# Top-k selection in a graph and mixture-of-depths block: ranks counted tile by tile in place of a digit search at the end

### What is the reference?

```python
xn = layernorm(x)
x = x + gnn(xn, edges) + mix(xn)
xn2 = layernorm(x)
w = xn2 @ wr + br                              # one weight per node
_, idx = top_k(w, 1562); sel = idx[:1561]      # ties: the lower node number first
y = gelu(xn2[sel] @ w1 + b1) @ w2 + b2
out = x + xn2; out[sel] += y * w[sel]
```

### What was edited?

The digit search is gone. Each weight now gets its bias at once and raises a signal (`weight_done`). TensorE turns a tile's weights into a row that stands in all partitions (`turn_weights`), ScalarE copies that row as three pieces of 42 into unused columns of `acc` (`keep_row`). A node's rank is counted against each other tile once: for tile r, VectorE compares all earlier rows with tile r's weights in three operations over r x 42 elements (`rank_earlier`), which sum along the row for tile r's own ranks and add up, element by element, in `ahead` for the earlier tiles; two operations compare the tile with its own row, with ties by a triangle (`rank_own`). At the end TensorE sums `ahead` over partitions with 25 one-column matmuls. From group 62 on, the one-hot matrix of the second slot is made on ScalarE, as the square of a difference and a Relu of 1 - 8 times it. Output tiles lie in other buffers (`final`), so that they can be made while the feed-forward weights are still in use; VectorE makes 16 tiles, ScalarE with GpSimd 9, in seven stores.

```diff
+        ahead = work[:, 258:258 + 63 * TILES].bitcast(f16).rearrange("p (t n) -> p t n", t=TILES)
+        def row_of(t):
+            return planes[:TOK, 0:3, t * TOK + 64:t * TOK + 64 + RANK_W]
+        def rows_before(t, k):
+            return planes[:TOK, k, 0:N].rearrange("p (t n) -> p t n", n=TOK)[:, 0:t, 64:64 + RANK_W]
...
+        by_vector = [0, 1, 2, 3, 4, 10, 11, 12, 13, 18, 19, 20, 21, 22, 23, 24]
+        by_pool = [5, 6, 7, 8, 9, 14, 15, 16, 17]
+        stores = ((0, 5), (5, 10), (10, 14), (14, 18), (18, 22), (22, 24), (24, 25))
...
 ScalarE
+            def keep_row(r):
+                act.wait_ge(row_turned, r + 1)
+                act.activation(row_of(r), in_threes(bank[5][:TOK, 0:3 * RANK_W]), ACT.Copy).then_inc(row_kept, 1)
+            def second_hots(first, end):
+                for g in range(max(first, shared_from), min(end, GROUPS)):
+                    n = g - shared_from
+                    wait_past(act, second_hot, n - 1)
+                    act.activation(squares[n % 2], keyrow[:, :], ACT.Square, bias=key_t[:, 1, g:g + 1], scale=-1.0)\
+                       .then_inc(hot_squared, 1)
+                    act.wait_ge(group_summed, g * 2 + 2)
+                    act.wait_ge(hot_squared, n + 1)
+                    act.activation(onehot[:, slot_of(g, 1), :], squares[n % 2], ACT.Relu, bias=onesf[:, 0:1], scale=-8.0)\
+                       .then_inc(second_hot, 1)
             def node_step(t):
                 s, r, f = t - 1, t - 2, ffn_tile(t)
+                groups = [g + HOTS_AHEAD for g in node_groups(t)]
+                if groups:
+                    second_hots(groups[0], groups[2])
...
                     take_turned(r)
+                    keep_row(r)
...
+                if groups:
+                    second_hots(groups[2], groups[4])
                 if f is not None:
                     gelu(f, 0)
                     gelu(f, 1)
+                if groups:
+                    second_hots(groups[4], groups[-1] + 1)
...
+            gelu(first, 0)
+            gelu(first, 1)
+            weigh_rows(0, 2)
+            keep(first)
+            weigh_rows(2, 5)
+            gelu(first + 1, 0)
+            weigh_rows(5, 7)
+            gelu(first + 1, 1)
+            weigh_rows(7, 9)
+            keep(first + 1)
+            gelu(first + 2, 0)
+            gelu(first + 2, 1)
+            keep(first + 2)
...
 VectorE
-                for k in range(2):
+                for k in range(2 if g < shared_from else 1):
...
-                dve.tensor_copy(w_all[:TOK, span(t.i, 1)], wcol[:TOK, :])
+                dve.tensor_scalar(w_all[:TOK, span(t.i, 1)], wcol[:TOK, :], br_rep[:TOK, :], None, ALU.add)\
+                   .then_inc(weight_done, 1)
...
+            def rank_earlier(r, k):
+                dve.wait_ge(weight_done, r + 1)
+                wait_past(dve, row_kept, r)
+                wait_past(dve, rank_link, 4 * r)
+                third = ahead[:TOK, 0:r, RANK_W * k:RANK_W * (k + 1)]
+                dve.scalar_tensor_tensor(third, rows_before(r, k), w_all[:TOK, r:r + 1], third, ALU.is_lt, ALU.add,
+                                         accum_out=rank_sums[:TOK, r, k:k + 1]).then_inc(rank_link, 1)
...
                 group(0)
+                earlier(0)
                 if s.exists():
                     invert_counts(s)
                 group(1)
                 if s.exists():
                     combine(s, 0, node)
                 group(2)
+                earlier(1)
                 if s.exists():
                     combine(s, 1, node)
                     weigh(s, node)
-                for q in range(3, 6):
-                    group(q)
+                group(3)
+                earlier(2)
+                group(4)
+                if r >= 0:
+                    rank_own(r)
+                group(5)
...
-            cur = kth_largest(hi, 0)
-            cur = kth_largest(low, 4)
...
+            for k in range(3):
+                rank_earlier(last, k)
...
+            rank_own(last)
+            dve.wait_ge(ahead_summed, 1)
+            pick(dve.tensor_tensor(ranks[:T], ranks[:T], bank[0][:T, 0:S], ALU.add))
+            pick(dve.scalar_tensor_tensor(chosen_w[:T], ranks[:T], float(KEPT), w_all[:T, :], ALU.is_lt, ALU.mult))
             dve.sem_inc(weights_chosen, 1)
+            for i in by_vector:
+                dve.wait_ge(y_kept, max(i, TILES - 4) + 1)
...
 TensorE
+            def turn_weights(r):
+                pe.wait_ge(weight_done, r + 1)
+                wait_past(pe, gelu2_done, 2 * ffn_before(r + 2))
+                n = 3 * RANK_W
+                pe.transpose(bank[5][:TOK, 0:n], w_all[0:n, r:r + 1].broadcast_to([n, TOK]), ident[:n, :n])\
+                  .then_inc(row_turned, 1)
...
                 if 0 <= r:
                     turn_normed(r)
+                    turn_weights(r)
...
+            ffn_up(first, 0, TILES)
+            ffn_up(first, 1, TILES)
+            pe.wait_ge(rank_link, 4 * TILES - 1)
+            sum_ahead(0, TILES - 1)
+            pe.wait_ge(rank_link, 4 * TILES)
+            sum_ahead(TILES - 1, TILES).then_inc(ahead_summed, 1)
+            for f in range(first, TILES):
+                if f > first:
+                    ffn_up(f, 0, TILES)
+                    ffn_up(f, 1, TILES)
+                ffn_down(f, 0, TILES)
+                ffn_down(f, 1, TILES)
```

More of the change, by code:

```diff
@@ L49 @@
 POOL_CHUNK = 4
-DVE_TILES = 15
+RANK_W = 42
+BEHIND_ALL = 3.0e38
+HOTS_AHEAD = 4
 PARTS = 65
@@ L261, in gps_block @@
         inverse = work[:TOK, 4562:4566]
-        hT = work[:, 1500:2500].rearrange("p (c n) -> p c n", c=HCHUNKS)
+        hT = ctmp[:, 1024:2024].rearrange("p (c n) -> p c n", c=HCHUNKS)
         n_xt = work[:, 2512:2762].rearrange("p (h n) -> p h n", h=2)
@@ L281, in kept, with in_threes, final, final_tiles @@
             return acc4[:TOK, h, :, span(t.i * TOK, C // RELS)]
+        ahead = work[:, 258:258 + 63 * TILES].bitcast(f16).rearrange("p (t n) -> p t n", t=TILES)
+        rank_sums = work[:, 1850:1850 + 4 * TILES].rearrange("p (t k) -> p t k", k=4)
+        ties = work[:, 1960:1960 + 3 * RANK_W]
+        squares = [work[:, 4092 + WIN * k:4092 + WIN * (k + 1)] for k in range(2)]
+        tile_first, rank_totals, ranks = (work[:, 2280 + 32 * k:2280 + 32 * k + TILES] for k in range(3))
+        chosen_w = work[:, 2380:2380 + TILES]
+        def row_of(t):
+            return planes[:TOK, 0:3, t * TOK + 64:t * TOK + 64 + RANK_W]
+        def rows_before(t, k):
+            return planes[:TOK, k, 0:N].rearrange("p (t n) -> p t n", n=TOK)[:, 0:t, 64:64 + RANK_W]
+        def in_threes(ap):
+            return ap.rearrange("p (k n) -> p k n", n=RANK_W)
+        def final(t):
+            if t < 10:
+                return node_w[:, 4096 + C * t:4096 + C * (t + 1)]
+            if t < 22:
+                return rows[:, t - 10, :].bitcast(f32)
+            return work[:, 2512 + C * (t - 22):2512 + C * (t - 21)]
+        def final_tiles(lo, hi):
+            if hi <= 10:
+                return node_w[:, 4096 + C * lo:4096 + C * hi].rearrange("p (t n) -> p t n", n=C)
+            if hi <= 22:
+                return rows[:, lo - 10:hi - 10, :].bitcast(f32)
+            return work[:, 2512 + C * (lo - 22):2512 + C * (hi - 22)].rearrange("p (t n) -> p t n", n=C)
         count_rows = sb("count_rows", [32 * (RELS - 1) + 1, TOK], f32)
@@ L324, in gps_block @@
         hot_done, group_summed, acc_added = sems("hot_done group_summed acc_added")
+        hot_squared, second_hot = sems("hot_squared second_hot")
         base_stored = [sem(f"base_stored{k}") for k in range(4)]
@@ L333, in gps_block @@
             "route_link xn2_done base2_done turned2 xt3_done hid_done gelu2_done y_done y_kept")
-        select_link, counts_ready, counts_summed, chosen = sems("select_link counts_ready counts_summed chosen")
+        select_link, weight_done, row_turned, row_kept, rank_link, chosen = sems(
+            "select_link weight_done row_turned row_kept rank_link chosen")
+        ties_made, ahead_summed, firsts_made = sems("ties_made ahead_summed firsts_made")
         weights_chosen, y_weighed, added = sems("weights_chosen y_weighed added")
@@ L457, in _ @@
             steps(sp, node_step, 4, TILES)
-            for c, made in ((0, 5), (3, 5), (1, 10), (4, 10), (2, 15)):
-                sp.wait_ge(added if c >= 3 else chosen, made)
+            for first, end in stores:
+                done, mine = (chosen, by_vector) if first in by_vector else (added, by_pool)
+                sp.wait_ge(done, mine.index(end - 1) + 1)
                 for lo, hi in ((0, 112), (112, TOK)):
-                    sp.dma_start(out[c * 5 * TOK:(c + 1) * 5 * TOK, :].rearrange("(t p) n -> p t n", p=TOK)[lo:hi],
-                                 finals[lo:hi, c * 5:(c + 1) * 5, :]).then_inc(final_stored, 16)
-            sp.wait_ge(final_stored, 16 * 10)
```

(137 more changed lines are left out.)

17 lines of the change are left out of this document (1 added, 16 removed).

### Where does the old version spend its time?

How to read it: one execution, slowest core, us unless ns; L and a number is a source line. 1 busy time by engine, 2 the same in 40 slices (tenths; PEclk the granted TensorE clock), 3 DMA queues, 4 the chain that set the end, 5 groups by cost and what they waited for, 6 DMA issues and landing times.

```text
span 609.5 us, 14500 instructions
## 1 busy us (share of the span) xinstructions
PE 540.3 (89%) x4515; PEld 465.2 (76%) x4516; DVE 467.4 (77%) x1885; ACT 255.1 (42%) x694; POOL 413.4 (68%) x450
## 2 busy tenths in 40 slices
PE   4347999979999889999999889999997999999960
PEld 3324666658999768999999779999996999998850
DVE  4945988876567488878777888888889888778766
ACT  3863543325776524333343333333332334343321
POOL 8557777775777777777777777777777777750005
PEclk9658999986999989999999999999998999999995
DMA  9547678783555644444444444444444444440006
GB/s 240 157 128 195 176 201 265 209 266 96 155 156 167 181 145 131 130 131 130 132 131 131 131 129 137 143 126 136 138 131 131 131 131 130 131 122 18 2 1 210
DMA packets 58777, 87.30 MB, mean 143 GB/s; under 512 B 13310, under 2 KB 45581, under 8 KB 58702
## 3 DMA queue, kind: packets, MB, share of 16 engines
q0 software_dynamic: 18816, 51.41, 30.1%
q1 hardware_dynamic: 38864, 33.38, 18.5%
q10 hardware_dynamic: 1022, 1.59, 0.9%
HBM read 70.33 MB, written 16.00 MB: 142 GB/s over the span
## 4 chain that ended last, share of the span: by engine, by line
PE 73%; DVE 14%; issue 3%; DMA 3%; ACT 3%; DVEq 2%; SPq 1%; POOL 1%; POOLq 0%
PE bank L1573 14%; PE bank L1554 13%; PE bank L1586 13%; PE bank L1358 9%; PE bank L1422 4%; PE bank L1496 3%; PE bank L1506 3%; PE bank L1544 3%; PE bank L1362 2%; PE bank L1336 2%; PE bank L1430 2%; DMA acc<-in_x 2%; DVE node_w L1323 2%; DVE onehot L930 1%; DVE acc L990 1%
## 5 line engine op out<-in xcount | busy, mean ns | idle before, releaser
L529 POOL DMA_INDIRECT rows<-table,src_t x392 | 376.6, 961 | 127.8 <-issue 101.7
L1358 PEld LDWEIGHTS bank<-onehot,rows 128*128 128x128 f16 x1568 | 87.0, 99 | 41.6 <-issue 34.0
L1358 PE MATMUL bank<-onehot,rows 128*128 128x96 f16 x1568 | 98.2, 207 | 17.2 <-DVE onehot L930 5.8
L943 DVE TENSOR_TENSOR acc<-bank,acc 128x192 f32 x196 | 69.3, 354 | 46.4 <-PE bank L1362 42.5
L1554 PE MATMUL bank<-node_w,acc 128*125 128x256 f32 x400 | 97.1, 387 | 0.0
L1573 PE MATMUL bank<-ctmp,node_w 128*128 128x125 f32 x800 | 95.7, 278 | 0.3
L930 DVE TENSOR_SCALAR onehot<-keyrow,key_t 128x96 f16<-128x96 f16 x392 | 85.2, 273 | 10.8 <-issue 3.1
L1573 PEld LDWEIGHTS bank<-ctmp,node_w 128*128 128x128 f32 x800 | 91.4, 192 | 1.3 <-ACT ctmp L724 1.1
L1586 PE MATMUL bank<-node_w,work 128*125 128x256 f32 x400 | 90.9, 379 | 0.0
L1554 PEld LDWEIGHTS bank<-node_w,acc 128*125 128x125 f32 x400 | 74.1, 190 | 10.6
L1586 PEld LDWEIGHTS bank<-node_w,work 128*125 128x125 f32 x400 | 73.0, 188 | 9.8
(11 more groups left out here) (241 smaller groups left out, 780.2 us busy)
## 6 DMA issues: line engine op xcount, KB each, us to landing
rows<-table,src_t POOLq DMA_INDIRECT x392
xt_d<-acc SPq DMA_DIRECT2D x25, 125.0 KB
work<-xt_d SPq DMA_DIRECT2D x25, 125.0 KB
work<-xn_d SPq DMA_DIRECT2D x24, 128.0 KB
work<-base_d SPq DMA_DIRECT2D x24, 128.0 KB
xn_d<-acc SPq DMA_DIRECT2D x25, 112.0 KB
base_d<-work SPq DMA_DIRECT2D x25, 112.0 KB
out<-node_w SPq DMA_DIRECT2D x5, 560.0 KB
```

The lines of the kernel that those rows point to most:

```text
L529: return pool.indirect_dma_start(into, None, table, bass.IndirectOffsetOnAxis(ap=idx, axis=0))
L943: dve.tensor_tensor(acc4[:, :, :, ds(col, NODES)], sums, acc4[:, :, :, ds(col, NODES)], ALU.add)
L1358: pe.matmul(bank[b][:, h * WIN:(h + 1) * WIN], rows_k[k][:, part * C + h * P:part * C + (h + 1) * P], hot_k[k], start=k == 0 and part == 0 ...
```

### What were the times without the change?

| | us |
|---|---|
| time, median of 3 runs (lowest to highest) | 611.24 (610.34 to 613.02) |
| profiled execution's own time | 611.36 |
| its span | 609.5 |
| busy: TensorE matmul / VectorE / ScalarE / GpSimd | 540.3 / 467.4 / 255.1 / 413.4 |
| last gather issued | 544.2 |
| first operation of the selection | 564.2 |

### What did the forecast say?

The prediction took GpSimd's gathers to pace the node pass, with TensorE busy throughout, and TensorE's feed-forward products to set the end. From 611.2 us, minus 15 for the tail, plus 3 for the pass: 599 us, range 593.5 to 606.

### Did it help?

Slower: a run takes 1.7% more time than it did.

The changed kernel takes 620.59 us (median of five, 619.66 to 625.2) against 610.57 us for the kernel before: a ratio of 1.0169, with a 95% interval of 1.0129 to 1.0208. It is slower; faster was forecast. The profiled execution took 625.2 us (span 623.5) and is the slowest of the five, so what the profile shows of the loss is up to 4.6 us more than the median's. Its mean granted TensorE clock was also the lowest, 0.948; the other four had 0.959 to 0.961.

The account below looks back on a forecast made before the run.

Parts of the forecast that it names:

- The tail saves 15 us: Behind the node pass: weights stand near 571, TensorE's feed-forward products then set the end near 594.5, saving 15 us.
- The 4.5 us for what follows the last of them: At the kernel's end: the last tile's eviction, product and small store need about 4.5 us.
- A step lasts 14.2 us, by the pace of GpSimd's gathers: Node pass: 48 gathers per 60 us and 17 groups per three steps make a step of 14.2 us.
- VectorE gains counts of up to 3.2 us a step and 0.6 us for ties, loses 1.5 us at most, and is full after tile 18 or so: Node pass, VectorE: 5.7 second slots per step leave, 1.5 us; counts growing to 3.2 us and ties of 0.6 us come.
- I charge 3 us for this, nearly all in late steps.: Node pass: added work on VectorE, ScalarE and TensorE together costs 3 us, nearly all in late steps.
- idle time of 2.4 us per step: Node pass: VectorE, busy 49.7 of 60 us, has about 2.4 us free in each 14.2 us step.
- strongest way to the other side: Node pass: squares and counts in the loop from relation sums to next step, 0.8 us on 24 steps, 615 us; slower 0.05.
- the rival's sum: Same case as the strongest way to the other side: 0.8 us on each of 24 steps costs 19 us, giving 615 us.

### Why was the prediction wrong?

The change made the kernel 1.7% slower, 620.6 us against 610.6 us, where 599 us were forecast. The main cause is in the node pass and not in the selection that the change is about: work that the change moved into the pass made its steps (one per tile) longer. From the first tile's own product on TensorE to the last one's the pass took 28.9 us more in the profiled execution, where 16.7 us were saved behind the last weight. Two things did it. The counts of ranks on VectorE are the larger: with them left out in the pass, and nothing else changed, the kernel took 602.4 us. ScalarE's second slots (the one-hot matrix of each group's second slot, which VectorE made before), computed ahead of the GELU, are the other: with them only moved behind the GELUs the kernel took 609.2 us. With both edits it took 595.5 us, and its pass was within 3 us of the one before; so these two are the loss but for those 3 us. About 1 us of the 3 is TensorE's turned weight rows, 0.11 us in each of the ten steps where TensorE is busy throughout; the row copies on ScalarE and the tie counts are not measurable beside them.

The two costs overlap. Undone alone they give back 18.2 and 11.4 us, together 25.1 us (differences of medians; the kernel before differed by up to 1.4 us from chip to chip). With the slots already behind the GELUs, the counts cost 13.7 us (609.2 to 595.5).

Point by point:

- *The tail saves 15 us.* Right. From the last tile's weight to the end it took 45.8 us before and 29.1 us after. The weights were expected some 7 us behind the last one and stood 6.6 us behind it; the count over 24 tiles was put at 1.2 to 1.4 us and took 1.27 us; TensorE's feed-forward products set the end, as said. The 4.5 us for what follows the last of them had no row behind them; they were 3.3 us.
- *A step lasts 14.2 us, by the pace of GpSimd's gathers.* A little short: steps 3 to 9 of the kernel before have a mean of 14.73 us, steps 20 to 23 one of 14.50 us.
- *VectorE gains counts of up to 3.2 us a step and 0.6 us for ties, loses 1.5 us at most, and is full after tile 18 or so.* The durations were nearly right: the longest three counts in the pass took 1.22 us each, 3.7 us together, and the ties 0.7 us. "Full after tile 18" was too late. With the slots behind the GELUs, VectorE waited in steps 12 to 17 for another engine only 0.2 us in all, and the first catch-up pair (steps 10 and 11, the first without feed-forward matmuls) was already 3.5 us longer than before.
- *"I charge 3 us for this, nearly all in late steps."* This step failed: the charge for the pass. The term measured 28.9 us in the profiled execution (some 27 us by the medians, if the tail saved 16.7 us there too), and another 3.9 us between the last own product and the last weight. Less than half of the 28.9 us, 11.6, came after step 17. The charge set VectorE's added work against an idle time of 2.4 us per step, taken from one stretch of 60 us, as if that idle time lay wherever work was added; and of ScalarE's new work it said that part stands ahead of the GELUs, but put no price on the place.

What the runs showed in its place:

First, a loop with 0.9 us to spare. VectorE's relation sums give the gate, the gate's tanh stands ahead of the GELU in ScalarE's order, the down products wait for the GELU, and the next step's relation products follow the down products on TensorE. In a late step before, the GELU's first half was done 0.9 us ahead of TensorE. The change put 1.74 us of second slots between gate and GELU, and a count of 1.0 us (where it runs over 18 tiles) ahead of each of the two pairs of relation sums; TensorE then waited for the GELU 16 times in the pass, 15.5 us, where it had waited once. That the order and not the load of the slots costs is shown by moving them behind the GELUs: no less work, 11.4 us less time, waits for the GELU of 3.2 us, and steps 3 to 9 from 15.18 back to 14.73 us.

ScalarE's two operations for a slot took 0.36 and 0.37 us, for 96 elements each; for one comparison VectorE took 0.27 us or less. By the Trainium skill ("ScalarE: Activation LUTs", section "What ACT_TABLE_LOAD costs") an activation with a per-partition bias takes about 280 ns and 0.83 ns per element, which gives an estimate of 360 ns here, 280 of them whatever the length; the trace agrees with the sum, with a median of 359 ns for the square and 374 ns for the Relu.

Second, VectorE where it has no idle time. In the first catch-up pair it was busy for 23.2 of 25.9 us even before, and in the last steps the counts fill it: 43.4 of 47.1 us with the slots behind the GELUs. In steps 20 to 23 before, VectorE waited for TensorE's group sums for 5.1 us; with the slots behind the GELUs, or with all of them on VectorE, it waited for no other engine. There the counts lengthen the step by their load: moving the second count behind the gate as well changed nothing (609.9 against 609.2 us), while the same move with the slots still ahead of the GELU gained 4.2 us. The first count was not moved in any run. Taking the load off VectorE by giving ScalarE the second slots did help, but only behind the GELUs: 609.2 us, against 622.7 us with all of them on VectorE and 620.6 us with ScalarE's ahead of the GELU. The Trainium skill ("Perfetto Trace Analysis", section "Optimizing Scalar/DVE Operations") says that such an offload may make sense where VectorE is saturated; these three runs agree, on the condition that the place in ScalarE's order has time to spare.

Third, the clock of TensorE, which fell behind waits in the catch-up pairs. In the changed kernel's two pairs (30.4 and 32.7 us) the mean granted clock was 0.89 and 0.84, before (25.9 and 26.9 us) 1.00 and 0.94; in steps 3 to 9, 12 to 17 and 20 to 23 it was 1.00 in both kernels. By these rounded values some 7 of the 28.9 us are the clock's, an estimate and an upper bound, as TensorE doesn't set the time throughout the pairs. No run held the waits and the clock apart, and the profiled execution is the one of five with the lowest clock.

The prediction named the loop as its strongest way to the other side, with 0.8 us on each of 24 steps and 615 us, and gave slower a chance of 0.05. For the slots that mechanism was the right one. For the counts it was the smaller part: most of what they cost comes from a full VectorE, which the prediction saw, but only for the last tiles and at no more than its 3 us. That 615 lies near 620.6 us says little for the rival's sum. What was missing are two questions that the rows of the kernel before answer: how far ahead of the down product the GELU is done, and in which steps VectorE waits for nobody.

### What carries over to other kernels?

In this kernel, added work on an engine that was busy less than half the time was nearly free only at places in its order where nobody waited; look in the timeline for who needs the next operation, and how long ahead of that need it is done. An idle share from one stretch doesn't hold for the steps with another mix (here those without feed-forward), where the engine may already be the one that sets the time. Where an engine's order is fixed by the program, try moving an added piece behind the operation that others wait for before judging its load.

### What did the hardware show that was not expected?

An idle stretch of TensorE can cost more than its length. At the second catch-up pair of the changed kernel (steps 18 and 19, the first of them without feed-forward matmuls) TensorE was busy for 1.31 of 4 us, with a wait for VectorE of 2.66 us in one piece, and from just behind that wait it ran at half the clock for some 7 us. Stretches of the changed kernel (the clock is the third number from the end):

```profile
474.00:478.00 4.00, 1.31 (x27) 1.07 (x25) 3.63 (x12) 2.02 (x7) 2.84 (x3) 1.00 0.33 98
478.00:480.00 2.00, 1.18 (x19) 1.04 (x17) 1.97 (x10) 1.72 (x6) 1.68 (x2) 0.54 0.29 78
480.00:482.00 2.00, 2.00 (x8) 1.62 (x7) 1.75 (x7) 1.67 (x6) 1.45 (x2) 0.50 0.45 129
482.00:484.00 2.00, 2.00 (x6) 1.55 (x5) 1.69 (x11) 1.62 (x5) 1.64 (x2) 0.50 0.64 182
484.00:486.00 2.00, 2.00 (x17) 1.75 (x16) 1.89 (x9) 0.00 (x0) 1.39 (x3) 0.75 0.67 212
486.00:488.00 2.00, 2.00 (x19) 1.71 (x18) 1.93 (x9) 0.00 (x0) 1.70 (x2) 1.00 0.45 127
```

The same four products there and one step later, at the lower and the full level:

```profile
480.17 1.92 PE L1605 MATMUL bank<-node_w,work 128*125 128x257 f32 x4
...
500.92 1.03 PE L1605 MATMUL bank<-node_w,work 128*125 128x257 f32 x4
```

This is 1.92 against 1.03 us. So this wait of 2.7 us was followed by a loss of about 3 us more, an estimate: half of the 7 us, as far as TensorE set the time there; it was busy without a gap from 480 us on. Not every such stretch did this: in the first catch-up pair of the kernel before, TensorE waited three times for VectorE, 3.6 us in all and 1.9 us at the longest, and the pair's mean clock was 1.00. The Trainium skill ("TensorE: Matmul & The Clock Gate", section "What's actually happening") says that the throttled state is the default and activity lifts it, with levels of 1.2 and 2.4 GHz; the trace agrees, with 0.50 after the idle stretch and 1.00 again in 486 to 488 us, when TensorE had been busy without a gap since 480.
